# An attention and mixture-of-experts block: query and key parts stored once, head outputs moved inside SBUF, softmax maxima loaded by SyncE

### What is the reference?

```python
# x: (8, 512, 128); 16 heads of 8; 8 experts, hidden 512, capacity 512, top 2
xn = layernorm(x)
# attention, causal, rotary embedding on q and k
q, k, v = xn @ Wq, xn @ Wk, xn @ Wv            # (8, 16, 512, 8) each
q, k = rope(q), rope(k)
attn = softmax(where(causal, q @ k.T / 8 ** 0.5, -inf))
a = (attn @ v).reshape(8, 512, 128) @ Wo
# routed experts on the same xn
logits = relu(xn @ rw1 + rb1) @ rw2 + rb2
vals, ids = top_k(logits, 2); p = softmax(vals)
# each token goes to its slot (< 512) of two experts
h = relu(disp @ ew1 + eb1); eo = h @ ew2 + eb2
out = x + a + sum over the two experts of p * eo
```

### What does the change do?

Queries and keys are laid out with the head as the fastest row index (the weights are permuted on the chip, the tables of cosines and sines come in that order). Their three parts are stored once instead of three times, and the loads of a quad, six transfers instead of two, make the copies. The heads' outputs and their sums go from SBUF to SBUF, eight transfers a quad of eight rows each, and the reciprocal is taken on a 128x512 tile of sums, also for the last batch. SyncE issues the loads of the maxima, where ScalarE did. The maxima are turned and negated one unit earlier; projections, ropes and splits stand at other units. The copy `xv` is gone, and with it `finish_gather`, `finish_loads`, `store_recip`, `spread_recip` and `load_recip`. The expert sums of all eight batches are added during the last batch, from four buffers; six were, and two behind it. The tile of zeros lies in `probs`, and ScalarE waits for the zeroing before it begins the loop.

```diff
             def store_parts(b, w):
                 sp.wait_ge(s["part3"], 2 * b + w + 1)
-                dst = qk_dram[bass.ds((2 * b + w) * P, P), :].rearrange("p (i j n) -> p i j n", i=PARTS, j=PARTS)
-                for r in range(PARTS):
-                    sp.dma_start(dst[:, :, r, :] if w == 0 else dst[:, r, :, :], parts[:, w]).then_inc(s["qk_stored"], 16)
+                for i in range(PARTS):
+                    dst = q_dram[b, :, i] if w == 0 else k_dram[b, i]
+                    sp.dma_start(dst, parts[:, w, i, :]).then_inc(s["qk_stored"], 16)
             def load_slot(b, j):
                 sp.wait_ge(s["qk_stored"], 96 * b + 96)
-                for w, dst in ((0, Q), (1, K)):
-                    src = qk_dram[bass.ds((2 * b + w) * P + j * 4 * DK, 4 * DK), :].rearrange("(h d) (t n) -> (d t) h n", d=DK, t=TERMS)
-                    sp.dma_start(dst[0:MROW, j], src).then_inc(slot_loaded[j], 16)
+                for k in range(PARTS):
+                    src = q_dram[b].rearrange("d i h n -> (d i) h n")[:, 4 * j:4 * j + 4, :]
+                    sp.dma_start(Q[k * PARTS * DK:(k + 1) * PARTS * DK, j], src).then_inc(slot_loaded[j], 16)
+                for i in range(PARTS):
+                    src = k_dram[b].rearrange("k d h n -> (k d) h n")[:, 4 * j:4 * j + 4, :]
+                    sp.dma_start(K[i:MROW:PARTS, j], src).then_inc(slot_loaded[j], 16)
+            def load_max(b, j):
+                g = QUADS * b + j
+                sp.wait_ge(s["negm_ready"], g + 1)
+                for k in range(2):
+                    sp.dma_start(Q[MROW + k:MROW + k + 1, j].rearrange("p h (t q) -> p (h t) q", q=P),
+                                 negm[:, j % 2, k, :]).then_inc(m_loaded[j], 16)
             def store_o(b, j):
                 g = QUADS * b + j
                 sp.wait_ge(s["o_copied"], g + 1)
-                sp.dma_start(o_dram[bass.ds(g * P, P), :], osb[:, j % 2, :]).then_inc(o_stored[j % 2], 16)
-+                at_least(sp, s["out_ready"], b - 1)
+                for dst, r in ((oT, 0), (den, DK)):
+                    for h in range(4):
+                        row = (4 * j + h) * DK
+                        sp.dma_start(dst[row:row + DK, b % 2, :],
+                                     osb[VW * h + r:VW * h + r + DK, j % 2, :]).then_inc(o_stored[j % 2], 16)
...
-                load_xv(b)
                 if b > 0:
                     next_slot(b - 1, 3)
                     store_o(b - 1, 2)
                 if has_experts(b):
                     load_expert(e, 0)
+                load_max(b, 1)
                 if not last:
                     next_slot(b, 0)
                 if b > 0:
                     store_o(b - 1, 3)
-                    finish_gather(b - 1)
-                    finish_loads(b - 1)
                 if has_experts(b):
                     load_expert(e + 1, 1)
+                load_max(b, 2)
...
             def finish_recip(b):
-                dve.wait_ge(s["d_loaded"], 16 * b + 16)
-                at_least(dve, s["rec_stored"], 16 * b)
-                v.reciprocal(rcomp[:], dcomp[:]).then_inc(s["rec_ready"], 1)
+                for p in range(2):
+                    dve.wait_ge(o_stored[p], 256 * (b + 1))
+                v.reciprocal(den[:, b % 2, :], den[:, b % 2, :]).then_inc(s["rec_ready"], 1)
             def finish_norm(b):
-                dve.wait_ge(s["o_loaded"], 16 * b + 16)
-                dve.wait_ge(s["rbc_loaded"], 16 * b + 16)
-                v.tensor_tensor(oT[:], oT[:], rbc[:], ALU.mult).then_inc(s["on_ready"], 1)
+                dve.wait_ge(s["rec_ready"], b + 1)
+                v.tensor_tensor(oT[:, b % 2, :], oT[:, b % 2, :], den[:, b % 2, :], ALU.mult).then_inc(s["on_ready"], 1)
...
-                        if a == 4 and j < 3:
+                        if a == 3 and j < 3:
                             neg_rest(b, j + 1)
...
-                            if (j, a) == (2, 1):
+                            if (j, a) == (1, 7):
                                 finish_recip(b - 1)
-                            if (j, a) == (3, 3):
+                            if (j, a) == (1, 9):
                                 finish_norm(b - 1)
-                            if (j, a) == (3, 10):
+                            if (j, a) == ((2, 6) if last else (3, 10)):
                                 finish_add(b - 1)
...
-                        if u == 3:
+                        if u == 2:
                             if j < 3:
                                 neg_first(b, j + 1)
...
-                        if u == 5:
-                            if j < 3:
-                                load_max(b, j + 1)
-                            elif not last:
-                                load_max(b + 1, 0)
...
-            PROJECTS_AT = (0, 2, 5, 7)
+            PROJECTS_AT = (0, 3, 5, 8)
...
-                        if u == 2:
+                        if u == 1:
...
                                 turn_max(b, j + 1)
...
             for kt in range(TS):
                 weigh_v(B - 1, 3, kt)
-            turn_o(2)
-            turn_o(3)
-            pe.wait_ge(s["o_scaled"], QUADS)
-            for i in range(TS):
-                ins = t.transpose(bank_proj[:, i * P:(i + 1) * P], otok[:, i * P:(i + 1) * P], ident[:])
-            ins.then_inc(s["ot_ready"], 1)
             pe.wait_ge(s["res_added"], B - 1)
             project_o(B - 1, QUADS * B)
```

More of the change, by code:

```diff
@@ L77, in build @@
     ffn_rows = nc.dram_tensor("ffn_rows", (N + CAP, C), F32, kind="Internal").ap()
[L78 to L83, removed]
+    q_dram = nc.dram_tensor("q_dram", (B, DK, PARTS, HEADS, S), BF16, kind="Internal").ap()
+    k_dram = nc.dram_tensor("k_dram", (B, PARTS, DK, HEADS, S), BF16, kind="Internal").ap()
     with ExitStack() as ctx:
@@ L101, in build @@
         sinT = sb("sinT", [P, S])
-        amask = sb("amask", [P, P])
+        eo = sb("eo", [P, TS * C])
+        amask = eo[:, 0:P]
+        tri = eo[:, P:2 * P]
+        wq = eo[:, 2 * P:3 * P]
+        wk = eo[:, 3 * P:4 * P]
         maskb = sb("maskb", [P, P], BF16)
         identb = sb("identb", [P, P], BF16)
-        tri = sb("tri", [P, P])
         ones = sb("ones", [P, P])
@@ L109, in build @@
         trash = sb("trash", [P, TS])
-        wq = sb("wq", [P, C])
-        wk = sb("wk", [P, C])
+        wqp = sb("wqp", [P, C])
+        wkp = sb("wkp", [P, C])
         wqr = sb("wqr", [P, C])
@@ L164, in build @@
         osb = sb("osb", [P, 2, S])
[L165 to L171, removed]
+        oT = sb("oT", [P, 2, S])
+        den = sb("den", [P, 2, S])
+        zeros = sb("zeros", [P, NT])
+        zrow = probs[:, 0, 0:TS * ROW]
         ffn = rope
@@ L190, in build @@
         ew_loaded = [sem(f"ew_loaded{i}") for i in range(2)]
-        ffn_loaded = [sem(f"ffn_loaded{i}") for i in range(2)]
+        ffn_loaded = [sem(f"ffn_loaded{i}") for i in range(4)]
         block = ctx.enter_context(nc.Block())
@@ L217, in _ @@
             load_x(0)
-            for dst, src in ((wq, Wq), (wk, Wk), (cosT, cos_in), (sinT, sin_in), (wv, Wv), (wo, Wo), (amask, amask_in)):
-                sp.dma_start(dst[:], src).then_inc(s["attn_loaded"], 16)
+            for dst, src in ((wq, Wq), (wk, Wk), (cosT[:], cos_in), (sinT[:], sin_in), (wv[:], Wv), (wo[:], Wo), (amask, amask_in)):
+                sp.dma_start(dst, src).then_inc(s["attn_loaded"], 16)
             load_x(1)
-            for dst, src in ((erow, erow_in), (tri, tri_in), (trash, trash_in), (small[7], token_in)):
-                sp.dma_start(dst[:], src).then_inc(s["route_loaded"], 16)
+            for dst, src in ((erow[:], erow_in), (tri, tri_in), (trash[:], trash_in), (small[7][:], token_in)):
+                sp.dma_start(dst, src).then_inc(s["route_loaded"], 16)
             for b in range(2, B):
@@ L326, in body @@
                     store_o(b - 1, 3)
-                    finish_gather(b - 1)
-                    finish_loads(b - 1)
                 if has_experts(b):
                     load_expert(e + 1, 1)
+                load_max(b, 2)
+                if prep is not None:
+                    store_parts(prep, 0)
                 if last:
                     sp.wait_ge(s["eo_added"], 16 * TS * E)
[L333 to L336, removed]
+                    sp.wait_ge(s["part3"], 2 * B)
+                    for i in range(4):
+                        load_ffn(i)
+                else:
                     next_slot(b, 1)
[L338 to L342, removed]
+                store_o(b, 0)
                 if prep is not None:
                     store_parts(prep, 1)
-                if b > 0:
-                    spread_recip(b - 1)
-                    load_recip(b - 1)
+                load_max(b, 3)
                 if last:
-                    load_ffn(2)
-                    load_ffn(3)
+                    for i in range(4, B):
+                        load_ffn(i)
                 else:
                     next_slot(b, 2)
-                    store_o(b, 1)
```

(95 more changed lines are left out.)

71 lines of the change are left out of this document (19 added, 52 removed).

### Where does the old version spend its time?

How to read it: one execution, slowest core, us unless ns; L and a number is a source line. 1 busy time by engine, 2 the same in 40 slices (tenths; PEclk the granted TensorE clock), 3 DMA queues, 4 the chain that set the end, 5 groups by cost and what they waited for, 6 DMA issues and landing times.

```text
span 558.8 us, 9621 instructions
## 1 busy us (share of the span) xinstructions
PE 464.5 (83%) x3385; PEld 253.4 (45%) x3385; DVE 357.0 (64%) x813; ACT 277.7 (50%) x519; POOL 268.0 (48%) x471
## 2 busy tenths in 40 slices
PE   3859987678988789798789889898799789897874
PEld 1324444344444445454456445464356445463433
DVE  3976958776668668767665676566654744564732
ACT  1434740244547546655645456454556445453761
POOL 4611200125788898894327732366226641275440
PEclk9979995885999999979999999999899989997997
DMA  5398810014523853854575535645575435144363
GB/s 150 100 278 273 255 41 1 2 43 144 193 63 100 280 175 84 269 150 119 164 253 118 142 84 160 202 99 140 148 261 126 121 88 166 42 100 82 102 198 106
DMA packets 86824, 78.50 MB, mean 140 GB/s; under 512 B 11344, under 2 KB 74500, under 8 KB 86664
## 3 DMA queue, kind: packets, MB, share of 16 engines
q1 hardware_dynamic: 76912, 73.87, 44.5%
q0 software_dynamic: 6656, 3.38, 4.4%
q10 hardware_dynamic: 3208, 0.64, 0.6%
HBM read 39.06 MB, written 43.38 MB: 148 GB/s over the span
## 4 chain that ended last, share of the span: by engine, by line
PE 60%; DVE 12%; POOL 8%; issue 8%; ACT 6%; DMA 3%; ACTq 2%; SPq 1%; POOLq 0%; DVEq 0%
PE bank L1041 13%; PE bank L1029 10%; PE bank L1008 8%; PE bank L1081 6%; PE bank L1088 5%; PE bank L988 5%; DVE rmax L494 4%; PE bank L963 4%; ACT probs L876 4%; POOL ffn_rows L749 4%; PE bank L1010 3%; POOL probs L761 2%; ACTq L848 2%; POOL slot_rows L733 2%; DMA Q<-negm 1%
## 5 line engine op out<-in xcount | busy, mean ns | idle before, releaser
L494 DVE TENSOR_REDUCE rmax<-bank 128x1 f32<-128x384 f32 (+3 forms) x352 | 213.6, 638 | 148.1 <-PE bank L1010 146.1
L876 ACT ACTIVATE probs<-bank 128x512 f32<-128x512 f32 x320 | 185.9, 599 | 189.9 <-PE bank L1029 189.0
L761 POOL TENSOR_SCALAR_AFFINE_SELECT probs<-probs 128x256 f32<-128x256 f32 (+1 forms) x320 | 128.7, 490 | 206.3 <-ACT probs L876 204.4
L1008 PE MATMUL bank<-K,Q 72*128 72x512 bf16 (+3 forms) x512 | 141.9, 318 | 3.8 <-DVE rmax L494 3.8
L1029 PE MATMUL bank<-Q,K 74*128 74x512 bf16 (+3 forms) x512 | 127.0, 311 | 15.4 <-ACT probs L876 12.3
L1010 PE MATMUL bank<-maskb,identb 128*128 128x128 bf16 x512 | 103.0, 229 | 0.0
L1041 PE MATMUL bank<-probs,vaug 128*32 128x512 f32 (+3 forms) x1024 | 90.5, 475 | 13.0 <-POOL probs L761 12.9
L1029 PEld LDWEIGHTS bank<-Q,K 74*128 74x128 bf16 x512 | 43.4, 100 | 88.4 <-issue 51.6
L733 POOL DMA_INDIRECT slot_rows<-xrow,slot x64 | 65.5, 1024 | 11.7 <-issue 11.7
L1008 PEld LDWEIGHTS bank<-K,Q 72*128 72x128 bf16 x512 | 52.1, 102 | 32.1 <-DVE rmax L494 11.1
L1010 PEld LDWEIGHTS bank<-maskb,identb 128*128 128x128 bf16 x512 | 52.8, 103 | 12.7 <-issue 2.3
(11 more groups left out here) (114 smaller groups left out, 406.9 us busy)
## 6 DMA issues: line engine op xcount, KB each, us to landing
qk_dram<-parts SPq DMA_DIRECT2D x48, 384.0 KB
Q<-qk_dram SPq DMA_DIRECT2D x32, 288.0 KB
K<-qk_dram SPq DMA_DIRECT2D x32, 288.0 KB
o_dram<-osb SPq DMA_DIRECT2D x28, 256.0 KB, 4.7
ffn_rows<-zrow SPq DMA_DIRECT2D x9, 256.0 KB, 4.9
slot_rows<-zrow SPq DMA_DIRECT2D x8, 264.0 KB, 6.1
dsp<-slot_rows SPq DMA_DIRECT2D x8, 264.0 KB, 3.3
res<-in_L_attn_x_dram SPq DMA_DIRECT2D x8, 256.0 KB, 2.9
```

The costliest lines, as they stand in the source:

```text
L494: v.tensor_reduce(rmax[:, j % 2, :].rearrange("p (h t) -> p h t", t=TS)[:, heads[0]:heads[-1] + 1, qt], bank_a[n % 3][:, 0:len(heads) * ke ...
L761: p.affine_select(out=tile, in_=tile, compare_op=ALU.is_ge, fill=0.0, base=0, pattern=pattern, channel_multiplier=-1).then_inc(s["probs_ma ...
L876: a.activation(probs[:, j % 2, u * 512:(u + 1) * 512], bank_b[u % 2][:], ACT.Exp, scale=SCALE).then_inc(s["exp_done"], 1)
L1008: t.matmul(bank[:, i * keys:(i + 1) * keys], Q[0:MROW, j, h, qt * P:(qt + 1) * P], K[0:MROW, j, h, 0:keys], start=True, stop=False)
```

### How fast was the old version?

| | before |
|---|---|
| median of three runs | 567.97 us |
| profiled execution, its own time | 560.66 us |
| its span | 558.8 us |
| TensorE (PE) busy | 464.5 us, 83% |
| VectorE (DVE) busy | 357.0 us, 64% |
| ScalarE (ACT) busy | 277.7 us, 50% |
| GpSimd (POOL) busy | 268.0 us, 48% |
| of the chain, ScalarE's issue of the maxima (ACTq L848) | 2% |
| TensorE's waits for the loads of the maxima (L1029) | 2.0 us in all, longest 1.0 |
| last product with values ends, in the profile | 548.4 us |
| DMA moved | 78.50 MB in 86824 packets |
| chain that ended last | PE 60%, DVE 12%, POOL 8%, issue 8%, ACT 6%, DMA 3% |

### Did it help?

Run time went up by 3.9%.

| | before | after |
|---|---|---|
| median | 567.79 us (4 runs, 563.06 to 571.59) | 588.17 us (4 runs, 587.22 to 589.39) |
| ratio, 95% interval | | 1.0389, 1.0322 to 1.0456 |
| profiled execution: its time / span | 560.66 / 558.8 us | 587.22 / 585.2 us |
| granted TensorE clock, mean | 0.929 | 0.880 |

The kernel is 3.9% slower. The page after: busy time, share of the span and instructions of each engine; packets and bytes; the chain that ended last by engine and by line; and three groups with their busy time, mean ns, and the idle time just before them.

The account below looks back on a forecast made before the run. TensorE leads the main loop, busy 53.49 of 60 us, with short waits and issue left. 568.0 - 21 (waits) + 5 (reciprocal in loop) + 6 (tail) = 558 us; predicted 557 us, range 544 to 570.

Parts of the forecast that it names:

- The gain: Main loop and expert layer: fewer TensorE waits on maxima issues, negated maxima and rope products, together about 21 us off.
- those behind ScalarE's issues of the maxima: Mid-quad: 64 issues at some 0.6 us, some 11 us in the chain; the expert layer waited 7.7 us behind them.
- for negated maxima before the expert rows are turned: Before expert rows are turned: TensorE waited 11.3 us; turning the maxima one unit earlier gives back say 8 us.
- for rope products: Main loop: of 12.2 us of waits for rope products, later projections may save 2 to 3 us.
- SyncE's time: Tail, after the last product: eight issues on SyncE at about 0.42 us each, 3.4 us.
- bytes and DMA queues: Loop: smaller stores, dropped DRAM copies and wider rows pay almost nothing; TensorE waited only 2.0 us for a load.
- its way to a slower end: Every batch: reciprocal and SyncE's 14 to 18 in-order issues a quad stall TensorE 3 us; about 575 us; slower 0.13.
- the reciprocal in the loop: Loop: VectorE has idle time and three banks let TensorE run ahead; 0.7 us for each of seven, 5 us on.
- Its duration: Reciprocal grown from 64 to 512 columns: 3.9 us, at 7.6 ns a column.
- The end: Tail: copy 0.6, issues 3.4, landing 2, reciprocal 3.9, scaling 0.7: 10.6 us where 4.9 stood, 6 us more.

### Why was the prediction wrong?

**The outcome and its main cause.** The kernel went from 567.8 to 588.2 us, where 557 us with 544 to 570 were forecast. The main cause is the number of transfers that SyncE issues, above all the eight small moves that carry a quad's head outputs and sums inside SBUF (a quad is four heads of a batch). With two moves a quad in place of eight, at the same bytes and nearly the same packets, but without bringing the right rows, the kernel took 559.6 us, 28.6 us less. The second cause is the reciprocal, which grew from 128x64 to 128x512: with only 64 of the 512 columns inverted the kernel took 568.9 us, 19.3 us less. With both cuts it took 540.7 us, 47.5 us less. Neither cause explains the loss alone. In total they add up, but not stage by stage: in batches 1 and 2, which have no experts, they overlap (14.7 and 5.9 us alone, 16.7 us together), and from the last batch on they give more together (5.7 and 4.2 us alone, 15.6 us together).

**The gain was there.** The forecast took 21 us off for waits: those behind ScalarE's issues of the maxima, for negated maxima before the expert rows are turned, and for rope products. TensorE's three waits fell from 7.7 to 1.3, from 11.3 to 3.0 and from 12.2 to 1.1 us. With the two new costs cut away the kernel was 27 us faster than the one before (ratio 0.9537, 0.9442 to 0.9633). This covers all parts of the change together; of them only the issuer of the maxima was tried by itself, and with two moves a quad it is worth some 7 us (559.6 against 566.5 us).

**The step that failed first: SyncE's time.** The forecast used the issue time of SyncE, 0.42 us, at the end of the kernel only. Its sum has no term for it in the loop, though the number of issues was known; there it looked at bytes and DMA queues, of which it said rightly that their relief would pay almost nothing. But SyncE issues in program order, and a quad now has 16 to 20 issues: six loads (3.4 us), eight moves (5.3 us), two loads of maxima (1.2 us), and stores or expert loads. In batches 1 and 2, which have no experts, a quad took some 11.9 us before. In the first of them SyncE issued for 43.9 of 53.5 us, against 15.8 of 47.4 us before, and loads of the maxima came behind 14 other issues. TensorE waited for them 15.8 us in the whole span, where 2.0 us were, 10.1 us of it in these two batches, and the two batches lost 15.3 us. More than half of that is not waiting: TensorE's products themselves took 9.9 us longer there, as its granted clock fell from 1.00 and 0.93 to 0.84 and 0.82. With two moves the batches got 14.7 us back, at a clock of 0.89. The prediction named this line of issues, together with the reciprocal, as its way to a slower end, 3 us in every batch and 575 us, and gave slower 13%: the mechanism was seen, but left out of the sum, and it struck in two batches and at the end, not evenly. The price of an issue was also too low: 0.62 to 0.64 us for 8 rows of 2 KB.

The Trainium skill, "DMA: Bandwidth & Descriptors", section "Issuing engines are not separate DMA queues", says that issuing on several engines saves only the sequencer's time to start a transfer, "which is usually small relative to the DMA itself". The traces bear out the first half: the last wait fell from 14.1 to 9.4 us when ScalarE took half of the last moves and the stores went behind them. They disagree with the second half for moves of 16 KB: eight cost 5.3 us of issue, and the reciprocal that waits for all of them began 1.4 us after the last issue was over.

**The step that was mis-sized: the reciprocal in the loop.** Its duration was forecast at 3.9 us and was 3.35 us. The forecast took 0.18 us for 16 columns from the chain, which shows only the part of an instruction that lies in it; the trace of the kernel before has that instruction at 0.25 us, and the same line through 0.25 and 0.545 us (6.1 ns a column) gives 3.3 us for 512 columns. Its cost to the loop was forecast at 0.7 us a batch, 5 us in all, because three PSUM banks should let TensorE run ahead. With 64 columns inverted, batches 1 to 6 got back 1.0 to 5.2 us each, about 14 us in all. Two things were missing in the forecast. While VectorE inverts, row maxima pile up, and the turn (transposition) of the maxima waits for them: TensorE's wait at that turn was 12.7 us, and 3.5 us with the short reciprocal; the wait before the first computation of scores fell from 10.8 to 5.3 us. That the change had put this turn one unit earlier may have made it worse; this was not tested. And the clock: the stretch from the values of batch 4 to those of batch 5 got 5.2 us back though its listed waits are only some 2 us shorter, and its granted clock went from 0.95 to 1.00.

The Trainium skill, "VectorE: DVE Perf Modes", section "First, the fixed hardware budget", has the reciprocal as an iterative divide with a repeat count of 8, without a duration. The traces agree that it is slow per column: from 64 to 512 columns it took 2.80 us more, 6.3 ns a column, against 1.0 ns for a maximum (682 ns at 512, 551 ns at 384 columns), six times as much. Whether the repeat count is the reason, no run shows.

**The end.** Between the last product with values and the last projection 4.9 us lay before; 10.6 us were forecast and 14.1 us came. The chain explains it: SyncE was still issuing the quad before and three stores, so the moves began 2.4 us after the copy was done, a wait that the forecast did not have; they took 5.5 instead of 3.4 us; it was 1.4 instead of 2 us to the reciprocal; then 3.35 and 0.7 us. The last batch up to that product also grew, from 34 to 41 us, with the clock at 0.83 instead of 1.00 and one wait of 3.7 us for row maxima; no term of the forecast stands for this. Two moves a quad alone left this stretch at 41.8 us, the short reciprocal alone at 37.4 us, both together at 33.4 us with the clock at 0.95. The start, by contrast, got 3.3 us shorter.

**What stays open.** The loads of a quad went from two issues to six (0.7 to 3.4 us of SyncE); this was not taken back alone. No run held the clock while the waits changed, so how much of each loss is the wait and how much the clock behind it is read from busy time and not tested. Of the 27 us that the kernel with both cuts gains, the shares of the smaller stores, of the earlier maxima and of the dropped trips through DRAM are not separated.

### To carry to other kernels

Add up the issue time of a queue over one period of the loop and compare it with the period of the shortest stage, before any saving in bytes is counted; here 0.3 to 0.8 us an issue decided, and 33% fewer bytes did not. What is urgent must not stand behind what is not in an in-order queue: the same loads were better on ScalarE with 14 issues ahead of them on SyncE, and better on SyncE with eight. A long instruction on an engine that is idle a third of the time still costs when short ones behind it feed the leading engine: spread it, or take it on fewer columns.

### What did the runs show of the hardware that I had not expected?

- A transfer's issue on SyncE takes about the same for 8 rows as for 32 (0.62 to 0.64 and 0.56 to 0.59 us), and differs by form: three loads of every third partition of K took 2.3 us, three of contiguous partitions of Q 1.1 us.
- The mean granted clock moved with the two costs: 0.929 before, 0.880 after, 0.887 with the short reciprocal, 0.899 with two moves, 0.932 with both. At 0.880 and at 0.932 the same 3365 products were busy 484.4 and 461.9 us, so 22.5 of the 49 us between the two spans are shorter busy time: with the waits went slower products.
